# Attention scores for the row maxima from three product terms, issued in pairs, with the side work around them cut up

**Profiler page.** How to read it: one execution, slowest core, us unless ns; L and a number is a source line. 1 busy time by engine, 2 the same in 40 slices (tenths; PEclk the granted TensorE clock), 3 DMA queues, 4 the chain that set the end, 5 groups by cost and what they waited for, 6 DMA issues and landing times. The chain is left out here.

```text
span 1462.4 us, 26367 instructions
## 1 busy us (share of the span) xinstructions
PE 1319.9 (90%) x8628; PEld 816.9 (56%) x8628; DVE 1008.6 (69%) x2231; ACT 694.9 (48%) x1330; POOL 534.6 (37%) x607
## 2 busy tenths in 40 slices
PE   5999999999993799889898889897499999999995
PEld 5999999999991233333333333232255665444442
DVE  6566666666661788989788888884267775577775
ACT  3433443344333377767676767666244444222221
POOL 2211121112103312476767576644100000377774
PEclk9999999999995799999999999999599999999998
DMA  7960000000003334150514243200278888567798
GB/s 218 405 248 2 0 0 0 0 0 0 0 1 97 80 86 102 43 154 33 143 50 116 61 97 90 65 10 6 99 273 281 286 284 275 173 189 188 184 180 98
DMA packets 98283, 168.78 MB, mean 115 GB/s; under 512 B 18607, under 2 KB 59958, under 8 KB 94998
## 3 DMA queue, kind: packets, MB, share of 16 engines
q1 hardware_dynamic: 88982, 152.17, 33.4%
q0 software_dynamic: 9216, 15.58, 6.8%
HBM read 95.97 MB, written 74.97 MB: 117 GB/s over the span
## 5 line engine op out<-in xcount | busy, mean ns | idle before, releaser
L1206 DVE TENSOR_REDUCE nm<-ps_m 128x1 f32<-128x512 f32 x512 | 328.3, 681 | 69.5 <-PE ps_m L763 67.3
L946 ACT ACTIVATE ex<-ps_e 128x512 f32<-128x512 f32 x512 | 288.2, 597 | 112.9 <-PE ps_e L778 110.4
L763 PE MATMUL ps_m<-stack 96*128 96x512 bf16 x512 | 200.0, 396 | 41.5 <-DVE nm L1206 29.5
L1788 POOL DMA_INDIRECT got<-expert_out,idx x144 | 141.0, 979 | 260.2 <-DMA expert_out<-yt 216.7
L778 PE MATMUL ps_e<-stack 98*128 98x512 bf16 x512 | 196.2, 385 | 14.5 <-ACT ex L946 11.9
L209 PE MATMUL y<-conv_w,X 128*128 (+1 forms) x1536 | 183.1, 276 | 0.0
L209 PE MATMUL y<-conv_w,hidden 128*128 (+1 forms) x1536 | 182.0, 275 | 0.0
L161 POOL TENSOR_TENSOR X<-X,gb 128x512 f32<-128x512 f32 x64 | 66.4, 1038 | 306.0 <-PE y L209 306.0
L209 PEld LDWEIGHTS y<-conv_w,X 128*128 128x128 f32 x1536 | 178.0, 193 | 0.0
L209 PEld LDWEIGHTS y<-conv_w,hidden 128*128 128x128 f32 x1536 | 176.6, 192 | 0.0
L1073 POOL DMA_INDIRECT dispatched<-R,sidx x144 | 142.2, 987 | 55.6 <-issue 48.1
(11 more groups left out here) (208 smaller groups left out, 1966.3 us busy)
## 6 DMA issues: line engine op xcount, KB each, us to landing
dispatched<-zrow SPq DMA_DIRECT2D x48, 512.0 KB, 5.5
rows<-dispatched SPq DMA_DIRECT2D x32, 768.0 KB, 5.2
expert_out<-yt SPq DMA_DIRECT2D x32, 768.0 KB, 3.7
gates_spread<-dense_gates SPq DMA_DIRECT2D x128, 128.0 KB, 3.7
parts_scratch<-parts SPq DMA_DIRECT2D x32, 384.0 KB, 2.6
stack<-parts_scratch SPq DMA_DIRECT2D x32, 384.0 KB, 7.0
stack<-parts_scratch SPq DMA_DIRECT2D x32, 256.0 KB, 6.0
wgu<-in_experts_gu SPq DMA_DIRECT2D x64, 128.0 KB, 2.1
```

The costliest lines, as they stand in the source:

```text
L763: pe.matmul(ps_m[M_BANK[u]][:], stack[par][2 * mp_][0:KT, h, q * P:(q + 1) * P], stack[par][2 * mp_ + 1][0:KT, h, :], start=True, stop=Tru ...
L946: act.activation(ex[:, 4 * (c % 2) + u % 4, :], ps_e[u % 2][:], ACT.Exp, scale=float(HD) ** -0.5).then_inc(exp_done, 1)
L1206: dve.tensor_reduce(nm[:, g % 2, u:u + 1], ps_m[M_BANK[u]][:], AX.X, ALU.max, negate=True).then_inc(max_ready, 1)
L1788: pool.indirect_dma_start(got[m % NG][:, k, :], None, dram["rows_y"], bass.IndirectOffsetOnAxis(ap=idx[:, m, k:k + 1], axis=0)).then_inc(g ...
```

**Timings so far.**

- time, median of 3 runs: 1461.46 us (1460.9 to 1462.15)
- the profiled execution's own time: 1464.46 us
- its span: 1462.4 us
- TensorE busy: 1319.9 us, 90%
- VectorE busy: 1008.6 us, 69%
- ScalarE busy: 694.9 us, 48%
- GpSimd busy: 534.6 us, 37%
- row maxima (VectorE, L1206): 328.3 us busy, 69.5 us idle before

**Computes.**

```python
a1 = jax.nn.softmax(jnp.einsum('bhqd,bhkd->bhqk', q1, k1) / scale, axis=-1)
a2 = jax.nn.softmax(jnp.einsum('bhqd,bhkd->bhqk', q2, k2) / scale, axis=-1)
attn = a1 - lam.reshape(1, H, 1, 1) * a2
o = jnp.einsum('bhqk,bhkd->bhqd', attn, v)
...
router_logits = jnp.einsum('bsd,ed->bse', x, router_w) + bias
topk_p, topk_i = jax.lax.top_k(router_probs, K)
```

**Patch.**

- Stage M takes three of the six product terms (48 rows). Map 0 has its terms on rows 0 to 47 of `stack`, map 1 on rows 64 to 111, and units alternate between the maps. Two are issued one after the other every second unit; only the very first group goes by one. The bank is `m % 3`.
- Stage X keeps all six terms; for map 1 it spans 112 rows, with the maxima on rows 0 and 1. VectorE clears rows 0 to 31 of the stacks of map 1 once, in the first steps.
- The middle parts, a copy of `rest` to bf16 on ScalarE before, are a subtraction on GpSimd (for sequence 0 as before). `q32` has two buffers.
- Statistics, the split of the maxima, the normalised output and the router are cut into pieces at neighbouring units on VectorE, some a few units later.
- The loads of the parts for map 1 are issued up to one group earlier.

```diff
+MAX_TERMS = 3
+MAXIMA_AT = (KT, 0)
+K_ROWS = (KM, 64 + MAX_TERMS * HD)
+
+def term_rows(m, k, count):
+    first = k * HD if m == 0 else (64 + k * HD if k < MAX_TERMS else (k - MAX_TERMS + 1) * HD)
+    return slice(first, first + count * HD)
...
-        M_BANK = [u % 3 for u in range(UNITS - 1)] + [1]
-        M_BACK = [4, 2, 4] + [3] * (UNITS - 4) + [2]
+        def scores_at(t, g, s):
+            return (s // 8, s % 8) if (t, g) == (0, 0) else (s % 2, s // 2)
...
# TensorE, stage M
-                        if not (isinstance(m, int) and m < 3):
-                            pe.wait_ge(max_ready, m - M_BACK[u] + 1)
-                        pe.matmul(ps_m[M_BANK[u]][:], stack[par][2 * mp_][0:KT, h, q * P:(q + 1) * P],
-                                  stack[par][2 * mp_ + 1][0:KT, h, :], start=True, stop=True
+                            slots = (u, u + 1) if u % 2 == 0 else ()
+                        if slots:
+                            m = 4 * UNITS * t + UNITS * g + slots[-1]
+                            if m >= 3:
+                                pe.wait_ge(max_ready, m - 2)
+                        for s in slots:
+                            m = 4 * UNITS * t + UNITS * g + s
+                            mp_, i = scores_at(t, g, s)
+                            h, q = 2 * g + i // 4, i % 4
+                            r = 64 * mp_
+                            pe.matmul(ps_m[m % 3][:], stack[par][2 * mp_][r:r + MAX_TERMS * HD, h, q * P:(q + 1) * P],
+                                      stack[par][2 * mp_ + 1][r:r + MAX_TERMS * HD, h, :], start=True, stop=True
+                                      ).then_inc(mxmm_done, 1)
...
# TensorE, stage X
-                        pe.matmul(ps_e[u % 2][:], stack[p][2 * m_ + 1][0:KM, h, c * P:(c + 1) * P],
-                                  stack[p][2 * m_][0:KM, h, :], start=True, stop=True).then_inc(smm_done, 1)
+                        pe.matmul(ps_e[u % 2][:], stack[p][2 * m_ + 1][0:K_ROWS[m_], h, c * P:(c + 1) * P],
+                                  stack[p][2 * m_][0:K_ROWS[m_], h, :], start=True, stop=True).then_inc(smm_done, 1)
...
# ScalarE
-                        for j, when in enumerate(((1, 5), (1, 12), (2, 1), (2, 8))):
-                            if (g, u) == when:
-                                middle(b, j)
...
# GpSimd
+            def lower_parts(b, j):
+                n = 4 * b + j
+                pool.wait_ge(hi_ready, n + 1).then_inc(pool_passed, 1)
+                pool.wait_ge(parts_ready, n).then_inc(pool_passed, 1)
+                hi = parts[:, j % 2, PLACE[j % 2][0], :]
+                pool.tensor_tensor(rest[:], q32[:, j % 2], hi, ALU.subtract).then_inc(rest_ready, 1)
+                pool.tensor_tensor(parts[:, j % 2, PLACE[j % 2][1], :], q32[:, j % 2], hi, ALU.subtract
+                                   ).then_inc(mid_ready, 1)
+                low(b, j)
...
# VectorE
+                for p in range(2):
+                    for j in (2, 3):
+                        dve.memset(stack[p][j][0:32], 0.0).then_inc(stack_cleared, 1)
...
-                    if u == 3 and has(t, g, "Mprev"):
-                        split_rows(mn)
-                    if u == 10 and has(t, g, "Xprev"):
+                    if u in (3, 4) and has(t, g, "Mprev"):
+                        split_rows(mn, u - 3)
+                    if u in (10, 11, 12) and has(t, g, "Xprev"):
...
-                            output(pn, pg)
+                            output(pn, pg, u - 10)
...
-                        if (g, u) == (0, 5):
-                            stats(b)
+                        if g == 0 and u in (5, 6, 7):
+                            stats(b, u - 5)
```

More of the change, by code:

```diff
@@ L431 @@
 KM = KT + 2
-def term_rows(m, k, count):
-    return slice(k * HD, (k + count) * HD)
 NR = 11
@@ L585, in attention @@
          shifted_ready, prob_exp, r_chain, mask_ready, rank_done, rows_out, slots_ready, scattered,
-         macc_ready, t_chain2, rows_free, mask_cleared, picks_kept) = [sem(n) for n in names]
+         macc_ready, t_chain2, rows_free, stack_cleared, mask_cleared, picks_kept) = [sem(n) for n in names]
         stored = [sem(f"stored{j}") for j in range(4)]
@@ L646, in load_stack @@
                     sp.dma_start(stack[par][j][term_rows(j // 2, k, count)].rearrange("p h t -> p (h t)"), src).then_inc(loaded[j], 16)
[L649 to L654, removed]
             def first():
@@ L662, in first @@
                 keep_parts(0, 3)
+                sp.wait_ge(stack_cleared, 4).then_inc(sp_passed, 1)
                 load_stack(0, 2, 0)
                 load_stack(0, 3, 0)
+                sp.wait_ge(consts_ready, 2).then_inc(sp_passed, 1)
+                for p in range(2):
+                    for j in (1, 3):
+                        sp.dma_start(stack[p][j][MAXIMA_AT[j // 2]:MAXIMA_AT[j // 2] + 2].rearrange("a h (n c) -> a (h n) c", c=P),
+                                     ones[0:KM - KT, :].unsqueeze(1).to_broadcast([KM - KT, HEADS * QT, P])
+                                     ).then_inc(ones_rows, 16)
             def step(t, g, par):
@@ L755, in step @@
                     if has(t, g, "M"):
[L756 to L759, removed]
-                        if not (isinstance(m, int) and m < 3):
-                            pe.wait_ge(max_ready, m - M_BACK[u] + 1)
-                        mp_, h, q = u // 8, 2 * g + (u // 4) % 2, u % 4
-                        pe.matmul(ps_m[M_BANK[u]][:], stack[par][2 * mp_][0:KT, h, q * P:(q + 1) * P],
-                                  stack[par][2 * mp_ + 1][0:KT, h, :], start=True, stop=True
-                                  ).then_inc(mxmm_done, 1)
+                        if (t, g) == (0, 0):
+                            if u % 8 == 0:
+                                for j in (0, 1) if u == 0 else (2, 3):
+                                    pe.wait_ge(loaded[j], 16 * len(STACK_LOADS[j % 2]) * (t + 1))
+                            slots = (u,)
+                        else:
+                            if g == 0 and u == 0:
+                                for j in range(4):
+                                    pe.wait_ge(loaded[j], 16 * len(STACK_LOADS[j % 2]) * (t + 1))
+                            slots = (u, u + 1) if u % 2 == 0 else ()
[11 more added lines that the diff above has]
+                                      ).then_inc(mxmm_done, 1)
                     if has(t, g, "X"):
@@ L901, in split @@
                 act.wait_ge(proj_done, n + 1)
-                if not (isinstance(n, int) and n == 0):
-                    act.wait_ge(rest_ready, n)
+                if not (isinstance(n, int) and n < 2):
+                    act.wait_ge(rest_ready, n - 1)
                 if not (isinstance(n, int) and n < 2):
@@ L1087, in step @@
                 if g == 1:
+                    if F:
+                        lower_parts(t + 1, 0)
                     if earlier and routed_to_slots(t - 3):
@@ L1100, in step @@
                     if F:
-                        low(t + 1, 2)
+                        lower_parts(t + 1, 2)
                     if sent:
@@ L1147, in _, with stats @@
             dve.memset(freed[:], 0.0).then_inc(rows_free, 2)
[L1149 to L1153, removed]
+            def stats(b, part):
+                if part == 0:
+                    dve.wait_ge(htok_ready, b + 1)
+                if part < 2:
+                    for q in (2 * part, 2 * part + 1):
+                        last = dve.bn_stats(fstats[:, q, :], htok[:, q, :])
+                    if part == 1:
+                        last.then_inc(f_stats, 1)
+                    return
                 dve.wait_ge(f_stats, b + 1).then_inc(dve_passed, 1)
@@ L1163, in take_rest, with split_rows @@
                     dve.wait_ge(parts_ready, n)
-                dve.tensor_tensor(rest[:], q32[:], parts[:, j % 2, PLACE[j % 2][0], :], ALU.subtract).then_inc(rest_ready, 1)
+                dve.tensor_tensor(rest[:], q32[:, j % 2], parts[:, j % 2, PLACE[j % 2][0], :], ALU.subtract).then_inc(rest_ready, 1)
             def first():
-                stats(0)
+                for part in range(3):
+                    stats(0, part)
+                for p in range(2):
+                    for j in (2, 3):
+                        dve.memset(stack[p][j][0:32], 0.0).then_inc(stack_cleared, 1)
                 for j in range(4):
                     take_rest(0, j)
-            def split_rows(n):
+            def split_rows(n, part):
+                src = psB[0:UNITS, 0:P]
+                if part == 1:
+                    dve.wait_ge(mp_chain, n + 1)
+                    dve.tensor_tensor(mp[:, 1, :], src, mp[:, 0, :], ALU.subtract).then_inc(rows_ready, 1)
+                    return
                 dve.wait_ge(nm_turned, n + 1)
@@ L1175, in split_rows, with output @@
                     dve.wait_ge(rows_stored, 16 * n)
-                src = psB[0:UNITS, 0:P]
                 dve.tensor_copy(mp[:, 0, :], src).then_inc(mp_chain, 1)
```

(85 more changed lines are left out.)

44 lines of the change are left out of this document (18 added, 26 removed).

**After the run.** Change in run time: +0.73%.

The changed kernel takes 1471.65 us (median of four runs, 1469.05 to 1475.9) against 1461.18 us in the same runs of the kernel before: a ratio of 1.0073 with a 95% interval of 1.0051 to 1.0095. It is slower by about 10 us, 0.7%. The profiled execution has a span of 1474.1 us against 1462.4.

What follows compares the result with a forecast made beforehand. VectorE was taken as the fullest engine in the 32 attention groups. About half of its 1.7 us starvation, less a little for the buffer, gave 0.75 us per group, 22 us over about 30 groups: 1461 - 22 = 1439 us, range 1412 to 1468.

Steps and rivals of the forecast that it cites:

- The saving of TensorE: Attention groups: two score matmuls on row halves run together; eight pairs save 8 x 0.22 = 1.8 us of TensorE per group.
- The start moves little: Outside the steady attention groups: the start and the tail were to move little; no size in us was given.
- Half of VectorE's starvation goes: Attention groups: about half of VectorE's 1.7 us wait for scores goes, less a little for the buffer: 0.75 us per group.
- The side work is only cut up: VectorE in the attention groups: its side work stays and is only cut up; no gain was put on it.
- The shallower buffer: Score banks: a pair needs two of three free, leaving one unread bank (0.68 us) ahead of VectorE instead of two.
- the rival: Attention groups: pairs wait for banks, other TensorE work between pairs starves VectorE, 0.5 us more per group, 1477 us; slower 0.19.

**Why the prediction was wrong.**

It forecast 1439 us, faster; measured were 1471.65 us, slower by 0.7%.

**The main cause: the row halves, with the layout of the stacks that they need.** With all six product terms on full rows, the stacks laid out as before, and everything else of the change kept, the kernel took 1453.9 us, 17.7 us less than with the halves. With the loads in another order the same two kernels, run beside each other, were 16.4 us apart. The profiled executions differ by 1474.1 - 1450.4 = 23.7 us: 16.8 of them in the six groups that hold a border between two sequences, 3.9 in the first sequence, and little elsewhere. Three things are in it.

- *The saving of TensorE, the step that failed.* The prediction said that two matmuls on row halves would run together and that eight pairs would save 1.8 us of TensorE per group. They do run together: a pair of 48-row matmuls lasts 0.39 us. But from a full-row matmul to the pair, and from the pair to the next full-row one, 0.32 us pass instead of 0.22. A pair with its two sides takes 0.64 us, two full-row matmuls take 0.22 + 0.43 = 0.65 us or a little more. Worked out for eight pairs that is 0.1 to 0.2 us per group and not 1.8. With three terms for both maps on the same half, where nothing can run together, the steps were 0.33 and 0.53 us: the 0.1 us belongs to the change of rows. The Trainium skill, TensorEngine Tiling (Array Packing), Key Properties, says that changing the tiling mode drains TensorE. The trace agrees, with 0.1 us for each change here. The prediction took the value products on column quarters as its evidence that tiles run together, and passed over what the same trace shows beside them: they start 0.31 us after a full-row score matmul, where a full tile starts after 0.22.
- *The loads of the stacks, which the prediction left out.* From 440 to 1040 us TensorE waited 25.8 us for loads, against 9.8 us in the kernel before and 14.5 us with full rows in the changed kernel; in the six groups with a border it was 11.2 against 2.3 us. In the three kernels whose map 1 lies on the new rows the packets of the queue took 29.2 to 29.7% of the DMA engines' time from 500 to 1000 us, in the five others 26.9 to 27.5%, for nearly the same bytes (33.2 to 33.6 MB). The kernel with 48-row matmuls on the old layout is among the five; it waited 9.6 us in all, and its groups with a border took 15.8 us instead of 19.3. So the slower loads go with the layout and not with the 48 rows; that this kernel hardly waits for them can come in part from its other groups, which are longer and leave the loads more time. No run has the new layout with full-row matmuls, so the share of the layout in the 17.7 us is not measured.
- *The clock, which the prediction left out too.* From 480 to 1000 us of the profiled executions TensorE was at 1.2 GHz for 70 us, before for 29 us, and with full rows in the changed kernel for 26 us. 44 us more at half clock can cost at most half of that, 22 us. In the six groups with a border it is 27 against 3 us, at most 12 us of their 16.8, and the longer waits are another 8.9. At five of the six, TensorE waited 1 to 3 us for loads, and the half clock came during or right after the wait; at one of them eight value products took 1.94 instead of 1.07 us. So about half of the loss is waiting, and the half clock can carry the rest; this is read from the traces, and no run set the clock by itself. In group 2, nearly undisturbed, halves and full rows take 15.7 and 15.9 us.

**The start moves little: wrong.** Sequence 0, from the first transpose of maxima to the fourth, takes 48.3 instead of 39.6 us. TensorE comes up to 2.4 GHz at about 511 us instead of 493 (matmuls start 0.22 and not 0.43 us apart from there on), and at the first border it waits 2.9 us for the stack and 1.3 us for the maxima. With the scores as before and the rest of the change kept, the same stretch takes 42.6 us, and with pairs on full rows 44.4 us. So 3.0 us come with the side work and the new order of loads, 1.8 with the pairs and their wait for all four stacks, 3.9 with the halves. Moving the last load alone left 48.2 us.

**Half of VectorE's starvation goes, and the time with it: the second half did not hold.** VectorE waited 26.8 instead of 33.5 us for scores in the 332 us that were forecast from, 0.3 and not 0.75 to 0.85 us per group. With pairs on full rows it waited 18.3 us, about the half that was forecast. But with the scores as before and the rest changed it waited 32.0 us, and that kernel was as fast within the noise (1455.6 and 1453.9 us). So less starvation of VectorE was not time won one for one. The prediction called VectorE the fullest engine; the windows that it read have TensorE busy for 71.4 and 71.7 of 80 us, and VectorE for 69.4 and 67.5.

**The side work is only cut up: put at nothing.** With the scores as before, and only the pieces, the middle parts on GpSimd and the order of loads left of the change, the kernel took 1455.6 us, 0.7% faster than before. The prediction gave the pieces and the order of loads no term. The shares are not separated.

**The shallower buffer, its strongest way to a slower kernel: not so.** With full rows the pairs have the same waits for banks and the kernel is as fast as with one matmul per unit (1453.9 and 1455.6 us). The sign of the rival was right and its reason wrong; that its 1477 us lies near the measured time is luck.

**The late maxima.** A reading of the trace put part of the loss on the store of group 3's maxima, queued behind the last load. Issued ahead of it, they came in time, TensorE waited for the stack instead (2.85 us at one border, 25.3 us over the attention), and the kernel took 1470.7 us, no less.

**What to carry to other kernels.**

Before packing two small matmuls into one array, count how often the layout changes on the way in and out: here 0.1 us on each side ate all but a tenth of the 0.22 us that a pair saves, because every pair stood between matmuls of another layout. If the trace already holds such a change, as at the value products here, read its price there. Ask also what the new layout does to the loads that fill it: here they grew slower, and TensorE waited for them at the border of nearly every sequence. And look at the granted clock beside the busy time, since here half clock came with these waits. What gained in the end was the side work, cut up and moved, with the loads reordered: 0.7% together.

**What the runs showed of the hardware that was not expected.**

- Going from 112 or 98 rows to 48 and back costs 0.1 us each way (0.32 to 0.33 instead of 0.22 us between starts), with both halves used or only one. Going from full rows to column quarters costs the same (0.31 to 0.32 us).
- A score matmul of 48 rows streams its 512 columns in the same 0.22 us as one of 96 rows, yet the clock came up later with it: at 511 to 522 us in the four kernels with 48 rows, at 493 to 495 us in the four with 96. The window of 480 to 520 us has 0.80 with 96 rows, 0.61 with 48 rows on two halves, 0.50 with 48 rows on one half, where TensorE was busy for 33.4, 30.8 and 34.2 us. With 96 rows and another order of loads it has 0.68, since the clock fell again after it had come up. What of it acts on the clock, the rows or the gaps between the layouts, these runs do not tell.
- The same bytes took the DMA engines 6 to 9% longer with the stacks of map 1 on rows 0 to 111 in the new order than on rows 0 to 97 (29.2 to 29.7% against 26.9 to 27.5% of their time). Which rows do it was not measured.
- The clock column and the durations agree: 0.61 over the 40 us from 480 us on is 31 us at half clock, up to 511 us, and matmuls start 0.22 us apart from 511 us on.
